# Softmax of the sampling mask by quarters on VectorE, tents on ScalarE, and fewer tap operations

## What was changed

Seven edits, all in the sampling stage. (1) The softmax of the mask is centred and divided by quarters on VectorE, all four ahead of the taps; GpSimd's two wide mask operations go. (2) All tents come from ScalarE, also those of quarter zero and the middle y tent of the other quarters, which GpSimd had worked out. (3) The first tap product of a quarter is written straight into the taps, without a clear and an add, and only the rest of the taps is cleared. (4) The taps go through PSUM in five groups of one column shift, in the order of DX_ORDER, and none is read from SBUF. (5) GpSimd starts quarter one after quarter zero's taps are made. (6) The bias of the projection is added in four parts, and the shift copies are split: SyncE's queue has shifts 1 and 2, GpSimd's -2 and -1; each is waited for only where its images are used. (7) The absolute maximum, its matmul and the flag move behind the 25 products of the first quarter.

```diff
...
 QT = NT // QUARTERS
 QTG = QT * G
 ADDENDS = WIN * WIN
-PER_BANK, TAP_GROUPS, RING = 8, 3, 4
-TAP_ORDER = (WIN * WIN - 1,) + tuple(range(WIN * WIN - 1))
+RING = 4
+DX_ORDER = (2, 3, 4, 0, 1)
+TENTS = 8
...
         tentX0, tentX1 = ([points(v[:, j * TN:(j + 1) * TN]) for j in range(3)] for v in (tok, th[:, KC * HW:]))
-        tentY0, tentY1 = ([points(v[:, j * TN:(j + 1) * TN]) for j in range(2)] for v in (tok[:, 3 * TN:], shared))
-        tprod0, tprod1 = points(tok[:, 5 * TN:6 * TN]), points(shared[:, WA_N:WA_N + TN])
-        smax, ssum = (tok[:, 6 * TN + i * QTG:6 * TN + (i + 1) * QTG] for i in range(2))
-        smax1, ssum1 = shared[:, 2 * TN:2 * TN + TG - QTG], th[:, KC * HW + 3 * TN:KC * HW + 3 * TN + TG - QTG]
+        tentY0 = [points(tok[:, (3 + j) * TN:(4 + j) * TN]) for j in range(3)]
+        tentY1 = [points(shared[:, j * TN:(j + 1) * TN]) for j in range(2)]
+        tprod0, tprod1 = points(tok[:, 6 * TN:7 * TN]), points(shared[:, WA_N:WA_N + TN])
+        smax, ssum = (blocks[:, 2 * TAPN + i * QTG:2 * TAPN + (i + 1) * QTG] for i in range(2))
         def tap_bank(n):
-            return PS[:, n % RING, :].rearrange("p (s c) -> p s c", s=PER_BANK)
+            return PS[:, n % RING, 0:WIN * QTG].rearrange("p (y c) -> p y c", y=WIN)
...
+        def shifted_copies(eng, shifts, s_done):
+            for d in shifts:
+                for q in range(NQ):
+                    lo, hi = max(0, -d), W - max(0, d)
+                    cuts = [lo, hi] if d % 2 == 0 else [lo, lo + 16, hi]
+                    for a, b in zip(cuts, cuts[1:]):
+                        eng.dma_start(xi[HALO + d][q * W + a:q * W + b, :, :],
+                                      xi[HALO][q * W + a + d:q * W + b + d, :, :]).then_inc(s_done, 16)
...
-            sp.wait_ge(s_xpb, 1)
-            sp.wait_ge(s_zero, 6)
+            sp.wait_ge(s_xpb, NG)
+            sp.wait_ge(s_zero, 4)
             mid = xi[HALO]
             for n in range(NIMG):
                 top, bot = slice(2 * n * W, (2 * n + 1) * W), slice((2 * n + 1) * W, (2 * n + 2) * W)
                 sp.dma_start(mid[top, HALO + BROWS:, :], mid[bot, HALO:2 * HALO, :]).then_inc(s_halo, 16)
                 sp.dma_start(mid[bot, 0:HALO, :], mid[top, BROWS:BROWS + HALO, :]).then_inc(s_halo, 16)
             sp.wait_ge(s_halo, 16 * 2 * NIMG)
-            for d in (-2, -1, 1, 2):
-                for q in range(NQ):
-                    lo, hi = max(0, -d), W - max(0, d)
-                    cuts = [lo, hi] if d % 2 == 0 else [lo, lo + 16, hi]
-                    for a, b in zip(cuts, cuts[1:]):
-                        sp.dma_start(xi[HALO + d][q * W + a:q * W + b, :, :],
-                                     mid[q * W + a + d:q * W + b + d, :, :]).then_inc(s_shift, 16)
+            shifted_copies(sp, (1, 2), s_shift[0])
             sp.wait_ge(s_flag, 1)
...
                 nc.gpsimd.memset(tapsA[b].rearrange("p y x c -> p (y x c)"), 0.0).then_inc(s_tz, 1)
             for d in (2, 3, 4, 0, 1):
                 if d == 0:
-                    pool.wait_ge(s_xpe, NT)
-                    nc.gpsimd.tensor_tensor(xi[HALO][:, HALO:HALO + NT, :], xi[HALO][:, HALO:HALO + NT, :],
-                                            rowpart("in_b").unsqueeze(1).broadcast_to([P, NT, C]), ALU.add).then_inc(s_xpb, 1)
+                    for g in range(NG):
+                        pool.wait_ge(s_xpe, (g + 1) * GT)
+                        rows = xi[HALO][:, HALO + g * GT:HALO + (g + 1) * GT, :]
+                        nc.gpsimd.tensor_tensor(rows, rows, rowpart("in_b").unsqueeze(1).broadcast_to([P, GT, C]), ALU.add).then_inc(s_xpb, 1)
                     pool.wait_ge(norms[0]["centred"], NCK)
                     pool.wait_ge(s_xct, 1)
                 if d == HALO:
...
             G_ = nc.gpsimd
-            mk = omr[:, 2 * KP:, QTG:]
-            per_point = lambda v: v.unsqueeze(1).broadcast_to([P, KP, TG - QTG])
-            pool.wait_ge(s_mask, 1)
-            G_.tensor_tensor(mk, mk, per_point(smax1), ALU.subtract).then_inc(s_exl, 1)
-            pool.wait_ge(s_mask, 2)
-            link(G_.tensor_tensor(mk, mk, per_point(ssum1), ALU.mult))
+            pool.wait_ge(s_zero, 6)
+            pool.wait_ge(s_halo, 16 * 2 * NIMG)
+            shifted_copies(pool, (-2, -1), s_shift[1])
+            pool.wait_ge(s_t0, 1)
             for qt in range(1, QUARTERS):
-                cols = slice(qt * QTG, (qt + 1) * QTG)
-                mk_ = omr[:, 2 * KP:, cols]
+                mk_ = omr[:, 2 * KP:, qt * QTG:(qt + 1) * QTG]
                 taps = tapsA[qt % 2]
                 if qt >= 2:
-                    pool.wait_ge(s_prod, ADDENDS * (qt - 2) + 1)
-                    pool.wait_ge(s_tcp, TAP_GROUPS * (qt - 1))
-                    link(G_.memset(taps.rearrange("p y x c -> p (y x c)"), 0.0))
-                pool.wait_ge(s_tent, 2 * qt)
-                G_.tensor_tensor(tentY1[0], tentY1[0], mk_, ALU.mult)
-                link(G_.tensor_tensor(tentY1[1], tentY1[1], mk_, ALU.mult))
-                for jy in (0, 2, 1):
+                    pool.wait_ge(s_tcp, WIN * (qt - 1))
+                    G_.memset(taps[:, 0:3, 3:], 0.0)
+                    link(G_.memset(taps[:, 3:].rearrange("p y x c -> p (y x c)"), 0.0))
+                made = TENTS * (qt - 1)
+                for jy, y_ready in ((0, 1), (2, 6), (1, 8)):
                     ty = tentY1[1] if jy == 2 else tentY1[0]
-                    if jy == 1:
-                        link(G_.tensor_tensor(ty, ty, tentY1[1], ALU.add))
-                        link(G_.tensor_tensor(ty, mk_, ty, ALU.subtract))
-                    for jx in range(3):
+                    pool.wait_ge(s_tent, made + y_ready)
+                    link(G_.tensor_tensor(ty, ty, mk_, ALU.mult))
+                    for jx, x_ready in ((0, 2), (2, 3), (1, 5)):
+                        if jy == 0:
+                            pool.wait_ge(s_tent, made + x_ready)
+                        o = taps[:, jy:jy + 3, jx:jx + 3]
+                        if (jy, jx) == (0, 0):
+                            turned_out = tentX1[jx].rearrange("p (i j) c -> p j i c", i=3)
+                            link(G_.tensor_tensor(o, ty.rearrange("p (i j) c -> p j i c", i=3), turned_out, ALU.mult))
+                            continue
                         link(G_.tensor_tensor(tprod1, ty, tentX1[jx], ALU.mult))
-                        o = taps[:, jy:jy + 3, jx:jx + 3]
                         ins = G_.tensor_tensor(o, o, tprod1.rearrange("p (i j) c -> p j i c", i=3), ALU.add)
-                        if (jy, jx) != (1, 2):
+                        if (jy, jx) != (1, 1):
                             link(ins)
+                    if jy == 0:
+                        pool.sem_inc(s_row, 1)
                 link(ins)
                 pool.sem_inc(s_taps, 1)
...
                                                bias=dw[:, k, 11:12], scale=dw[:, k, 10:11])
             ins.then_inc(s_gelu, 1)
-            for i, cols in enumerate((slice(0, QTG), slice(QTG, TG))):
-                act.wait_ge(s_exl, i + 1)
-                nc.scalar.activation(omr[:, 2 * KP:, cols], omr[:, 2 * KP:, cols], ACT.Exp).then_inc(s_exp, 1)
+            def exps(qt):
+                act.wait_ge(s_exl, qt + 1)
+                part = omr[:, 2 * KP:, qt * QTG:(qt + 1) * QTG]
+                nc.scalar.activation(part, part, ACT.Exp).then_inc(s_exp, 1)
+            exps(0)
+            ox_, oy_ = (omr[:, i * KP:(i + 1) * KP, 0:QTG] for i in range(2))
+            for to, src in ((tentX0, ox_), (tentY0, oy_)):
+                nc.scalar.activation(to[0], src, ACT.Relu, scale=-1.0)
+                nc.scalar.activation(to[2], src, ACT.Relu)
+                nc.scalar.activation(to[1], src, ACT.Abs).then_inc(s_row, 1)
+            for i, to in enumerate((tentX0, tentY0)):
+                act.wait_ge(s_row, i + 1)
+                nc.scalar.activation(to[1], to[1], ACT.Identity, bias=const("ones")[:, 0:1], scale=-1.0).then_inc(s_row, 1)
+            for qt in range(1, QUARTERS):
+                exps(qt)
             act.wait_ge(s_ome, NT)
             def tents(qt):
+                made = TENTS * (qt - 1)
                 ox_, oy_ = (omr[:, i * KP:(i + 1) * KP, qt * QTG:(qt + 1) * QTG] for i in range(2))
+                nc.scalar.activation(tentY1[0], oy_, ACT.Relu, scale=-1.0).then_inc(s_tent, 1)
+                nc.scalar.activation(tentX1[0], ox_, ACT.Relu, scale=-1.0).then_inc(s_tent, 1)
+                nc.scalar.activation(tentX1[2], ox_, ACT.Relu).then_inc(s_tent, 1)
                 nc.scalar.activation(tentX1[1], ox_, ACT.Abs).then_inc(s_tent, 1)
-                nc.scalar.activation(tentX1[0], ox_, ACT.Relu, scale=-1.0)
-                nc.scalar.activation(tentX1[2], ox_, ACT.Relu)
-                nc.scalar.activation(tentY1[0], oy_, ACT.Relu, scale=-1.0)
-                nc.scalar.activation(tentY1[1], oy_, ACT.Relu)
-                act.wait_ge(s_tent, 2 * qt - 1)
```

(133 more changed lines are left out.)

## The program it belongs to

```python
inp = jnp.transpose(x, (0, 2, 3, 1))
xproj = inp @ in_w + in_b
...
x1 = jax.nn.gelu(x1, approximate=False)
offset = x1 @ off_w + off_b
mask = jax.nn.softmax((x1 @ mask_w + mask_b).reshape(N, H, W, G, P), -1)
out = _dcnv3_core(xproj, offset, mask)
out = out @ out_w + out_b
...
samp = (v00 * (1 - wx) + v01 * wx) * (1 - wy) + (v10 * (1 - wx) + v11 * wx) * wy
return jnp.einsum('hwpc,hwp->hwc', samp, m)
```

## The kernel as it stood

| | before |
|---|---|
| median of three runs | 1178.92 us |
| profiled execution's own time | 1178.88 us |
| its span | 1177.1 us |
| mean granted clock of TensorE | 0.895 |
| PE busy | 975.1 us (83%) |
| DVE busy | 469.9 us (40%) |
| ACT busy | 308.1 us (26%) |
| POOL busy | 336.2 us (29%) |

### Profiler output for the unedited kernel

The page is one execution under the profiler, slowest core; times in us unless marked ns, Lnnn a source line. Parts: engine busy times, 40 slices in busy tenths (PEclk is TensorE's granted clock), DMA queues, the critical chain, the costliest instruction groups (busy, mean ns, idle before and its releaser), DMA issues.

```text
span 1177.1 us, 18539 instructions
## 1 busy us (share of the span) xinstructions
PE 975.1 (83%) x6290; PEld 806.3 (69%) x6291; DVE 469.9 (40%) x770; ACT 308.1 (26%) x763; POOL 336.2 (29%) x418
## 2 busy tenths in 40 slices
PE   7988566789439999999995498977189999999992
PEld 5665466677339999999994232225179999999982
DVE  2926997897830000000002599976800000000004
ACT  2333012200401111111111441002434444444431
POOL 4050188860012333333333120000023333333320
PEclk8979578899759999999997599988589999999995
DMA  3029700001975444445453079966854445444526
GB/s 138 0 42 168 140 2 1 1 1 67 420 304 192 178 178 178 178 178 183 178 179 145 12 238 212 236 136 275 352 195 178 178 178 178 182 179 178 183 94 218
DMA packets 38413, 189.97 MB, mean 161 GB/s; under 512 B 6656, under 2 KB 9088, under 8 KB 25344
## 3 DMA queue, kind: packets, MB, share of 16 engines
q1 hardware_dynamic: 27528, 156.02, 39.6%
q0 software_dynamic: 7920, 25.70, 6.7%
q10 hardware_dynamic: 2928, 7.76, 2.2%
HBM read 73.57 MB, written 20.95 MB: 80 GB/s over the span
## 4 chain that ended last, share of the span: by engine, by line
PE 69%; DVE 9%; POOL 8%; DMA 8%; issue 3%; ACT 2%; SPq 1%; DVEq 0%; ACTq 0%; POOLq 0%
PE PS L1467 23%; PE PS L1478 23%; PE PS L1559 6%; DMA arena<-in_ex 4%; POOL shared L475 3%; POOL blocks L478 3%; PE PS L1528 3%; PE PS L1416 2%; DVE tokens L1201 2%; PE PS L1327 2%; PE PS L1320 2%; PE PS L1458 2%; PE PS L1350 1%; DMA blocks<-th_d,cur_g 1%; PE PS L1363 1%
## 5 line engine op out<-in xcount | busy, mean ns | idle before, releaser
L1467 PEld LDWEIGHTS PS<-blocks,tokens 128*128 128x128 f32 x2496 | 295.3, 194 | 9.4 <-issue 4.2
L1467 PE MATMUL PS<-blocks,tokens 128*128 128x128 f32 x2496 | 296.3, 278 | 4.3 <-ACT blocks L715 1.9
L1478 PE MATMUL PS<-arena,blocks 128*128 x1248 | 282.6, 379 | 1.8 <-DVE blocks L1186 0.9
L1478 PEld LDWEIGHTS PS<-arena,blocks 128*128 128x128 f32 x1248 | 231.0, 190 | 30.8 <-issue 2.6
L1416 PE MATMUL PS<-ctab,tokens 128*128 128x128 f32 x800 | 109.2, 292 | 30.1 <-ACT tokens L643 18.2
L1184 DVE COPY blocks<-PS 128x256 f32<-128x256 f32 x39 | 16.6, 425 | 281.4 <-PE PS L1478 281.4
L1186 DVE TENSOR_TENSOR blocks<-PS,tokens 128x256 f32<-128x256 f32 x39 | 16.6, 425 | 279.6 <-PE PS L1478 279.6
L1416 PEld LDWEIGHTS PS<-ctab,tokens 128*128 128x128 f32 x800 | 95.2, 150 | 44.3 <-DVE tokens L969 33.9
L969 DVE TENSOR_TENSOR tokens<-arena,PS 128x1024 f32<-128x1024 f32 x96 | 109.6, 1216 | 9.0 <-ACT PS L637 5.9
L503 POOL DMA_INDIRECT y_d<-blocks,cur_s x78 | 78.1, 1001 | 60.7 <-POOL cur_s L519 59.1
L499 POOL DMA_INDIRECT blocks<-th_d,cur_g x78 | 77.0, 987 | 60.4 <-POOL cur_g L495 57.8
(11 more groups left out here) (250 smaller groups left out, 1033.5 us busy)
## 6 DMA issues: line engine op xcount, KB each, us to landing
tokens<-arena SPq DMA_DIRECT2D x78, 1024.0 KB, 4.7
arena<-in_ex SPq DMA_DIRECT2D x16, 2048.0 KB, 21.9
arena<-cpad_d SPq DMA_DIRECT2D x48, 304.0 KB, 10.9
arena<-y_d SPq DMA_DIRECT2D x16, 512.0 KB, 7.5
arena<-arena SPq DMA_DIRECT2D x8, 600.0 KB, 12.1
cpad_d<-arena ACTq DMA_DIRECT2D x6, 722.0 KB, 8.1
th_d<-tokens POOLq DMA_DIRECT2D x2, 2048.0 KB, 14.8
arena<-arena SPq DMA_DIRECT2D x8, 320.0 KB, 10.1
```

The source lines that it names most:

```text
L1467: ins = T.matmul(PS[:, 1 + 2 * buf + j // 4, (j % 4) * P:(j % 4 + 1) * P], w1cur[buf][:, k * HID + j * P:k * HID + (j + 1) * P], xT[:, k], ...
L1478: ins = T.matmul(PS[:, 5, 0:C], hT[buf][:, j], arena[:, bass.ds(e * EW + (KC * HID + j * C), C)], start=(j == 0), stop=(j == KH - 1))
```

## Forecast, written ahead of the run

VectorE was taken to bound the sampling: 157.7 plus 4 x 28.4 plus 4.9 gives 276.3 us, 2 us more the last product, the last sum at 279.4, 6.4 us earlier. Forecast 1172 us, between 1164 and 1178.

## Timing with the edit

The kernel now needs 0.73% less time.

| | before | after |
|---|---|---|
| median | 1181.05 us (5 runs) | 1172.52 us (5 runs, 1169.77 to 1177.04) |
| ratio to before, 95% interval | | 0.9927 (0.9901 to 0.9952) |
| profiled execution's own time | 1178.88 us | 1173.90 us |
| its span | 1177.1 us | 1171.7 us |
| mean granted clock | 0.895 | 0.897 |

What follows compares the result with a forecast made beforehand.

Steps and rivals of the forecast that it cites:

- GpSimd's quarter: GpSimd's tap making in the sampling: two multiplies, one add, part of the clear and most tent waits go, about 35 to 29 us.
- VectorE at its own pace: Product loop: VectorE rarely waits, so 157.7 plus 4 x 28.4 plus 4.9 us for the absolute maximum gives 276.3 us.
- The 2 us set aside for TensorE's lag and the flag: End of the product loop: another 2 us for TensorE's lag at half clock and the flag; last product at 278.3 us.
- Tile 15: Ahead of the last softmax step: its gate products end on TensorE at 132.3 us, and the softmax can't pass it.
- From tile 15 to quarter zero's taps: On VectorE: remaining softmax steps about 8.7 us, then 20 tap operations, 15.8 us with gaps; taps made at about 157 us.
- The last sum: End of the sampling on TensorE: last sum at 279.4 us, 6.4 us earlier than 285.75.
- The time: Whole kernel: 1172 us, between 1164 and 1178; faster by over 0.5% 0.57, within 0.5% 0.35, slower 0.08.
- Only then does GpSimd start, 2 us later than before: Start of GpSimd's quarter one: it begins only after quarter zero's taps, made at about 157 us, 2 us later than before.
- All that follows: After the sampling: everything, the expert loads too, hangs on the last sum and moves with it, 6.4 us earlier.
- The way to slower: Sampling: GpSimd stays the pace at 32 us a quarter and starts late; sum 2 us later, 1181 us; slower 0.08.

## Review

### Why the prediction was right, and where some of its terms were not

The main cause: before the change GpSimd, which makes the tap weights of quarters one to three, set the pace of the product loop. It started a quarter every 34.6 to 35.5 us, while VectorE needs 25 x 1.135 = 28.4 us for a quarter's products, so VectorE waited 15.4 us in the loop. The change cut GpSimd's quarter to 29.4 us, and the waits fell to 0.6 us. With three idle multiplies added to each of GpSimd's quarters, which made its chain of three quarters 102.2 us long (100.9 before the change, 87.1 after it), the changed kernel took 1182.73 us, 1.0004 times the kernel before (0.9985 to 1.0023): all of the gain hangs on that cut.

Where a stretch is counted below, it starts at the end of TensorE's gate products of tile 15, the last tile, which the last step of the softmax needs, and ends with TensorE's last sum of the sampling. It was 153.4 us and is 144.2: the product loop went from 133.3 to 118.5 us, and it starts 5.6 us later in the stretch (24.6 us after tile 15 instead of 19.0). Point by point:

- GpSimd's quarter, forecast to go from about 35 to about 29 us: measured 34.6 to 35.5 and 29.4. The total was right, its parts were not. The forecast took off two multiplies and one add; the rows of one quarter show 13 operations of 1.41 us before and 12 after, and 9 adds of 1.21 us before and 8 after, so one of each. Start to start the two are 2.8 us. The clear and the wait for tents between two quarters gave about as much: 3.9 us from the last add of a quarter to the next quarter's first operation became 1.2.
- VectorE at its own pace, forecast as 4 x 28.4 us and 4.9 us for the absolute maximum: measured 118.5 us for the whole loop. Right. The 2 us set aside for TensorE's lag and the flag did not come: VectorE did not wait for TensorE once, though the granted clock was 0.74 in the stretch of 150 to 180 us, and the flag's two small operations took 0.4 us. Before, 3.0 us of waits for TensorE stood in the loop. This term was mis-sized.
- Tile 15, forecast to end at 132.3 us as before: it ended at 134.9 us. In this execution the granted clock was 0.79 instead of 0.90 over the first 33 us, ahead of all that was changed, and the chain was 3.3 us late from there; by the end of tile 15 2.6 us of that were left. From tile 15 to quarter zero's taps the forecast was 24.7 us and 24.0 was measured.
- The last sum, forecast at 279.4 us: measured 279.10. That is closer than the steps were, and so in part luck: the late tile 15 (+2.6 us) was met by the missing lag (-2.1) and the shorter way from tile 15 to the first product (-0.8). Counted from tile 15 the change is worth 9.2 us, where the forecast's terms gave 6.4. The medians differ by 8.5 us.
- The time, forecast at 1172 us: measured 1172.52. This too is closer than the gain was. The forecast took about 7 us off 1178.92 us, the median of three runs; with five runs the kernel before has 1181.05 us, and the measured gain is 8.5.
- "Only then does GpSimd start, 2 us later than before": counted from tile 15 it was 24.11 us against 22.75, so 1.4 later.
- All that follows was to move with the last sum. It nearly did: the last sum came 6.65 us earlier and the profiled span became 5.4 us shorter.
- The way to slower (GpSimd stays the pace with quarters of 32 us) did not happen. That it was a real danger shows in the run with its quarter lengthened: there VectorE waited 3.2, 6.0 and 2.0 us for taps, and the gain was zero.

GpSimd is off the path only by a little, as its quarter of 29.4 us is still longer than VectorE's 28.4. The timeline of ScalarE in the changed kernel, 150 to 260 us, shows when its copies of GpSimd's taps into PSUM begin; one copy takes about 0.4 us:

```profile
190.94 1.50 ACT L663 ACTIVATE PS<-blocks 128x320 f32<-128x320 f32 x4
...
220.42 1.50 ACT L663 ACTIVATE PS<-blocks 128x320 f32<-128x320 f32 x4
```

VectorE had made the last product of quarter zero at 187.85 us, 3.5 us before the first of these copies was done; the absolute maximum (187.78 to 192.71) covers that. It begins quarter two at about 221.3 us, 0.5 us after the copy that it needs. So with no other work between quarters zero and one VectorE would wait for GpSimd again; this is read from the rows and was not tried.

What the prediction took as given was the order. It said that the softmax can't pass tile 15, and did not price the 5.3 us for which VectorE then waits for tiles 14 and 15, nor look for work to put there. With quarter zero's taps made ahead of the last four tiles the kernel took 1164.50 us, ratio 0.9868, and the stretch from tile 15 to the last sum was 139.4 us instead of 144.2. So "all the softmax first" cost 4.8 us of what the shorter GpSimd chain had won. In that run too VectorE waited for no taps inside the loop; GpSimd, let go when the masks are ready, had started 5.8 us earlier against tile 15.

Two other parts are worth nothing in time by themselves. With the absolute maximum of 4.93 us put back ahead of the loop the kernel took 1170.48 us, and the stretch was shorter by 0.4 us. VectorE makes it in either place without a wait around it, so it costs its 4.9 us once in both: behind quarter zero it fills the wait for GpSimd's first taps, and ahead of the loop it delays the start so much that there is no such wait. With copies and bias as before the kernel took 1172.28 us, the stretch equal. Before the change the copies' traffic ended at about 141 us, and the first product came at 151.

In this order of work GpSimd's late start, behind quarter zero's taps, is needed. Started 15.6 us earlier, it ran beside VectorE's tap operations, which read both inputs from SBUF; 13 of these then took 1.8 us instead of 0.79, the loop began 13.6 us later against tile 15, and the time was 1186.59 us. What the early start saves GpSimd is worth nothing, as VectorE is the pace.

Not settled: what each part of the cut in GpSimd's quarter is worth in the kernel's time. The rows size them (1.5 us a quarter for the middle tent on ScalarE, 1.3 for the first product written in place, 2.7 for the shorter clear and the tents' order), but only their sum was tested. That the tap of each quarter which VectorE had read from SBUF now comes from PSUM shows in the traces as 4.73 us for the first product before and 1.13 after, but was not tried alone. With GpSimd's long quarter put back it was worth nothing; with GpSimd shortened it may be worth up to 3.6 us, an estimate from these two rows.

### What to carry to other kernels

Where one engine makes weights and another uses them quarter by quarter, compare the two periods (here 34.6 and 28.4 us): shortening the longer one pays only until its waits are gone (here at 29.4 us, with 4.9 us of other work between two quarters), and from there the start of the loop is what counts. Before moving work to the head of a stage, look at which input comes last there, and put into that wait the work that doesn't need it. When a term of the forecast comes from a time in the trace, count the result from a common event close to the change, or a shift of the clock far ahead of it is read as the change's.

### What the runs showed of the hardware

VectorE operations with both inputs in SBUF and GpSimd operations that read SBUF hold each other up; products with one input in PSUM do not (in the changed kernel 28.36 / 25 = 1.13 us each beside GpSimd, and 73.61 / 65 = 1.13 over a stretch whose last 32 us have no GpSimd operation). In the kernel before, the first product of the loop read both inputs from SBUF, and the timeline of 108 to 172 us shows it beside a GpSimd operation that ended at 154.98:

```profile
151.16 3.82 POOL L457 TENSOR_TENSOR arena<-arena,tokens 128x1728 f32<-128x1728 f32 x1 [6.30 <-DVE tokens L945]
...
151.33 4.73 DVE L969 TENSOR_TENSOR tokens<-arena,blocks 128x1024 f32<-128x1024 f32 x1
```

It ended 1.08 us after that, about the length of one product: it had waited. GpSimd's next operation, in turn, ran from 155.06 to 157.33 us, 2.27 us, where its like took 1.40 in the next quarters. The Trainium skill, "SBUF — State Buffer", section "SBUF: two separate sides", states that such a pair takes an exclusive lock, in which the second to come is blocked for the whole of the first; the two rows agree. With many short operations in turn the price was smaller than whole blocking gives: in the run with GpSimd started when the masks are ready a multiply and an add of GpSimd and two operations of VectorE took 3.55 us together (VectorE's starts at 151.30 and 154.85 us), where one after the other they would take 2.78 + 1.58 = 4.36 us. VectorE paid 1.0 us for each operation and GpSimd 0.4. Why it was less, the runs don't show.

The granted clock of the first 33 us had one of two values in the seven traces, 0.90 (before, GpSimd's quarter longer, quarter zero's taps early) or 0.79 (the other four), with the same instructions in that stretch. The matmuls behind that stretch began at 32.1 to 32.6 us in the three and at 35.6 to 36.0 in the four. The difference is not kept to the end: with the maximum put back ahead of the loop they began at 35.89 us, and tile 15 still ended at 131.9, as the clock was better between (0.88 in 33 to 100 us, where the kernel before had 0.85).
